# Forty row gathers of an embedding tower: a memset of 480 columns behind each, three in flight, and new orders of the engines' work

## The edit

Behind each gather GpSimd now writes zeros to a tile `rest` of 128 x 480 floats that nothing reads, and the next gather waits until that write is done. Gather k now waits for gather k-3, from the start on, where it waited for k-2 before (the first four excepted). The orders of TensorE, VectorE and ScalarE are other ones. The work in them is the same. The six transposes stood behind 21, 21, 53, 57, 68 and 84 steps in TensorE's order (with 16, 16, 45, 49, 59 and 76 sums) and now stand behind 21, 21, 39, 75, 75 and 82 steps (with 13, 13, 31, 63, 71 and 71 sums).

```diff
-DEEP, LATER = 4, 2
+DEEP, LATER = 0, 3
+REST = 480
...
-    PE = ("cast*2 look*5 cast*1 look*3 step*3 look*5 cast*1 look*4 sum*1 step*4 look*7 sum*2 step*7 sum*4",
-          "look*7 cast*1 look*3 sum*1 step*7 sum*5 look*1 sum*3 look*9 tr*2 step*7 sum*4 step*5 sum*4 step*4",
-          "sum*9 step*4 sum*4 step*4 sum*4 step*4 sum*4 step*4 tr*1 sum*4 step*4 tr*1 sum*4 step*9 sum*6 step*2",
-          "tr*1 step*4 sum*4 step*4 sum*8 step*4 sum*5 step*4 part*1 tr*1 step*4 part*1 step*6 sum*12 step*7",
-          "sum*6 step*4 sum*5 step*6 sum*6 step*4 sum*10 h1*3")
-    DVE = ("hot*10 mult*2 hot*8 mult*2 hot*1 mult*1 hot*4 mult*4 hot*4 mult*1 hot*1 mult*1 hot*4 mult*55",)
-    ACT = ("ids*1 ahot*1 ids*1 ahot*1 ids*1 stack*1 ahot*2 ids*1 stack*1 ahot*2 stack*1 ahot*3 ids*1 stack*1",
-          "ahot*3 stack*3 zsave*1 stack*3 zsave*1 psave*1 stack*1 psave*1 zsave*2")
+    PE = ("cast*2 look*5 cast*1 look*3 step*3 look*4 cast*1 look*5 step*4 sum*3 look*4 cast*1 look*3 sum*4",
+          "step*4 look*4 step*3 look*6 sum*4 step*7 sum*2 look*10 tr*2 step*5 sum*9 step*6 sum*4 step*7 sum*5",
+          "tr*1 step*4 sum*6 step*4 sum*4 step*4 sum*4 step*9 sum*4 step*4 sum*10 step*4 sum*4 step*7 tr*1",
+          "sum*8 tr*1 step*7 tr*1 sum*5 step*4 part*2 step*4 sum*8 step*7 sum*4 step*4 sum*4 step*4 sum*7",
+          "step*6 sum*6 step*4 sum*10 h1*3")
+    DVE = ("hot*10 mult*1 hot*2 mult*1 hot*6 mult*1 hot*1 mult*1 hot*1 mult*1 hot*4 mult*1 hot*1 mult*3 hot*4",
+          "mult*1 hot*1 mult*1 hot*2 mult*55")
+    ACT = ("ids*1 ahot*1 ids*1 ahot*1 ids*1 stack*1 ahot*2 ids*1 stack*1 ahot*2 ids*1 stack*1 ahot*3 stack*1",
+          "ahot*3 stack*4 zsave*1 stack*1 zsave*1 stack*2 psave*2 zsave*2")
...
+        rest = sb("rest", [P, REST])
...
+        rested = sem("rested")
...
             for k in range(TILES * NFG):
                 f, t = divmod(k, TILES)
+                if k:
+                    pool.wait_ge(rested, k)
                 ahead = LANES if k < DEEP else LATER
                 for old in range(max(k - LANES, 0), k - ahead + 1):
                     wait_row(pool, old)
                 pool.indirect_dma_start(
                     out=emb[t][:, f * E:(f + 1) * E], out_offset=None, in_=tables[f],
                     in_offset=bass.IndirectOffsetOnAxis(ap=idx[t][:, f:f + 1], axis=0),
                 ).then_inc(row_landed[k % LANES], 16)
+                pool.memset(rest[:, :], 0.0).then_inc(rested, 1)
```

## What the kernel has to compute

```python
def _L0_rec_ref(inputs, bilinear_matrices):        # inputs [2048, 40, 32], matrices [780, 32, 32]
    iidx, jidx = jnp.triu_indices(num_fields, k=1)
    xi = inputs[:, iidx, :]
    xj = inputs[:, jidx, :]
    return jnp.einsum('bpd,pde,bpe->bp', xi, bilinear_matrices, xj)
...
e = jnp.stack([tbl_0[ids[:, 0]], tbl_1[ids[:, 1]], ...], axis=1)   # 40 tables of 1,000 to 125,000 rows
z = _L0_rec_ref(e, L0_rec_bilinear_matrices)
h = jnp.concatenate([z, dense_ctx], axis=1)
h = jnp.maximum(h @ W_top1 + b_top1, 0.0)          # 796 -> 512
h = jnp.maximum(h @ W_top2 + b_top2, 0.0)          # 512 -> 256
y = h @ W_top3                                     # 256 -> 1
```

## Where the time went without the edit

| what | value |
|---|---|
| median of 3 runs | 138.86 us (137.07 to 139.18) |
| the profiled execution's own time | 138.47 us |
| span of its slowest core (core 1) | 136.7 us |
| spans of the eight cores | 130.9 to 136.7 us |
| core 1: TensorE busy, VectorE busy | 115.0 us (84%), 86.4 us (63%) |
| core 1: 40 gathers, first and last start | 5.9 and 90.2 us |
| cores 0, 7, 3: span, TensorE's longest wait for gathered rows | 130.9 and 4.7 us; 131.2 and 8.4 us; 136.1 and 10.3 us |
| core 0: first and last gather start | 6.2 and 83.8 us |

### Profiler output for the unedited kernel

One profiled execution on the slowest core, in us unless ns is written; L12 is line 12 of the kernel. 1 busy time (PEld: TensorE's weight loads), 2 busy tenths in 40 slices (PEclk: granted clock), 3 DMA queues, 4 the chain that ended last, 5 costly groups with the idle time before them and its releaser, 6 DMA issues.

```text
span 136.7 us, 2915 instructions; the slowest of 8 cores (130.9 to 136.7 us)
## 1 busy us (share of the span) xinstructions
PE 115.0 (84%) x1150; PEld 65.1 (48%) x1150; DVE 86.4 (63%) x104; ACT 43.6 (32%) x70; POOL 40.6 (30%) x44
## 2 busy tenths in 40 slices
PE   0569898899999999999400399999999999999993
PEld 0323445356366744544200155445886455456780
DVE  0198297998479698889810029898560898950311
ACT  2694989799798200010000100110022000011131
POOL 0272065345546343545454535520000000000000
PEclk9999999999999999999985569999999999999999
DMA  3799965223332133302322143335000000000000
GB/s 72 193 276 277 329 170 87 46 53 72 84 86 75 17 86 86 89 23 29 83 77 80 48 91 82 86 103 142 0 0 5 0 0 0 5 2 0 0 0 0
DMA packets 7775, 10.09 MB, mean 74 GB/s; under 512 B 2385, under 2 KB 4946, under 8 KB 7762
## 3 DMA queue, kind: packets, MB, share of 16 engines
q1 hardware_dynamic: 5904, 9.14, 23.8%
q0 software_dynamic: 1280, 0.66, 4.5%
q10 hardware_dynamic: 578, 0.12, 0.5%
HBM read 9.90 MB, written 0.00 MB: 72 GB/s over the span
## 4 chain that ended last, share of the span: by engine, by line
PE 40%; DMA 39%; issue 10%; POOL 6%; ACT 1%; SPq 1%; POOLq 1%; DVE 0%; DVEq 0%; ACTq 0%
DMA emb<-in_tbl,idx 36%; PE t_ps L628 14%; PE z_ps L651 13%; POOL emb L433 6%; PE t_ps L664 5%; PE t_ps L674 3%; DMA idx<-in_ids 3%; PE t_ps L688 2%; PE t_ps L616 1%; PE t_ps L694 1%; POOLq L361 1%; PE z_ps L645 0%; ACT h2t L505 0%; DVE h_sum L553 0%; ACT h1t L503 0%
## 5 line engine op out<-in xcount | busy, mean ns | idle before, releaser
L544 DVE TENSOR_TENSOR prod<-t_ps,x_t 128x1024 f32<-128x1024 f32 (+1 forms) x49 | 54.9, 1165 | 27.5 <-issue 15.8
L433 POOL DMA_INDIRECT emb<-in_tbl,idx x40 | 40.4, 1009 | 50.3 <-DMA emb<-in_tbl,idx 37.5
L628 PE MATMUL t_ps<-x_t,w 32*128 32x256 f32 x420 | 37.9, 402 | 1.4 <-issue 0.9
L628 PEld LDWEIGHTS t_ps<-x_t,w 32*128 32x128 f32 x420 | 27.3, 187 | 18.1 <-issue 17.4
L651 PE MATMUL z_ps<-prod,pick 128*32 128x512 f32 (+1 forms) x248 | 33.3, 549 | 0.3 <-DVE prod L544 0.3
L527 DVE TENSOR_SCALAR hot<-ids_all,ramp 128x1024 f32<-128x1024 f32 x32 | 22.3, 750 | 5.5 <-ACT ids_all L451 4.9
L602 PE MATMUL t_ps<-hot,look 128*32 128x256 f32 x352 | 24.4, 410 | 1.4 <-DMA look<-in_tbl_look 1.0
L602 PEld LDWEIGHTS t_ps<-hot,look 128*32 128x32 f32 x352 | 12.2, 116 | 12.5 <-issue 5.1
L651 PEld LDWEIGHTS z_ps<-prod,pick 128*32 128x32 f32 x248 | 8.6, 109 | 13.8 <-issue 8.8
L469 ACT ACTIVATE hot<-gap,back 128x1024 f32<-128x1024 f32 x12 | 13.8, 1151 | 1.0
L463 ACT ACTIVATE gap<-ids_all,back 128x1024 f32<-128x1024 f32 x12 | 13.8, 1149 | 0.1
(11 more groups left out here) (20 smaller groups left out, 23.1 us busy)
## 6 DMA issues: line engine op xcount, KB each, us to landing
w<-in_w_quads SPq DMA_DIRECT2D x10, 256.0 KB, 3.0
w<-in_w SPq DMA_DIRECT2D x7, 256.0 KB, 2.8
look<-in_tbl_look SPq DMA_DIRECT2D x3, 512.0 KB
look<-in_tbl_look SPq DMA_DIRECT2D x2, 640.0 KB, 11.2
emb<-in_tbl,idx POOLq DMA_INDIRECT x40
w<-in_W_top SPq DMA_DIRECT2D x4, 128.0 KB
w<-in_w_quads SPq DMA_DIRECT2D x3, 128.0 KB, 2.1
w<-in_w_quads SPq DMA_DIRECT2D x2, 192.0 KB, 10.7
```

The source lines that it names most:

```text
L433: pool.indirect_dma_start(out=emb[t][:, f * E:(f + 1) * E], out_offset=None, in_=tables[f], in_offset=bass.IndirectOffsetOnAxis(ap=idx[t][ ...
L544: dve.tensor_tensor(prod[:, o % PRING, :].rearrange("p (two c) -> p two c", two=2)[:, :, 0:s.n * B], t_ps[:, bank:bank + 2, 0:s.n * B], xj ...
L628: i = pe.matmul(t_ps[:, plan.slot["step", k][0], x * B:(x + 1) * B], w[a:a + E, col:col + P], x_t[a:a + E, s.q, :], start=True, stop=True)
```

## Timing with the edit

Change in run time: -4.7%.

The changed kernel takes 131.70 us, the median of 10 runs (130.69 to 133.67), where the kernel before takes 138.52 us (10 runs). The ratio is 0.953 with an interval of 0.947 to 0.959. It is faster by 4.7%, about 6.8 us; the forecast was 127.2 us, and its range ended at 131.5 us. A time is the median of all runs, while a ratio and its interval leave out executions that ran over 1.5% above the fastest of their kernel or with one group of four cores slowed, so the two can differ a little.

What follows compares the result with a forecast made beforehand. The prediction took TensorE's wait for GpSimd's gathers as the limit: span 136.7 - 10.8 (wait) - 1.5 (clock) + 1 (small waits) = 125.4 us, plus 1.8 us of execution time above span, makes 127.2 us; range 123.5 to 131.5 us.

Steps and rivals of the forecast that it cites:

- the wait for gathered rows: TensorE at the fourth transpose: its 10.8 us stand for gathered rows was to go entirely.
- three gathers in flight, spaced by a memset: GpSimd's gathers: one every 1.8 us (0.94 gather, 0.27 issue, 0.5 memset, a little more issue) instead of about 2.2 us.
- The memset, estimated at 0.5 us: GpSimd, behind each gather: 0.5 us, taken from ScalarE's copy of 512 columns (533 ns).
- The 1 us of small waits: TensorE at the third and the last group: about 1 us was to come back as small waits.
- 1.5 us of clock: TensorE after the removed wait: the granted clock, 0.90 for 15 us, was to give back about 1.5 us.
- the fourth transpose standing 18 steps later: TensorE's order: it would reach the fourth transpose, 18 steps later, at about 79 us without a wait.
- that the first stage would stay as it was: Time up to the first transpose: the sum had no term for any change there.
- VectorE's busy share of 63%: VectorE over the span: its 63% busy share was said to speak against a new limit there.
- The rival of the prediction: Gathers take 2.4 us each, TensorE waits some 12 us or more later, about 139 us; slower by over 2%: 0.03.

## Review

### Why the prediction was half right

**Main cause of the gain: the wait for gathered rows is gone.** Before, TensorE stood 10.8 us at the fourth transpose, and the clock fell to 0.70 there. The prediction said that three gathers in flight, spaced by a memset, would come every 1.8 us instead of every 2.2 us and end this wait. They come every 1.73 us after the first stage (2.0 us in it on the slowest core, 1.85 us in the mean from the fifth to the last), and it did. The memset, estimated at 0.5 us, took 0.51 us. With GpSimd's part of the change alone, and the old orders, the kernel took 130.89 us, 0.954 (0.939 to 0.969) of the time before, as the full change does (0.953, 0.947 to 0.959). From the first transpose to the end the slowest core needed 80.4 us instead of 91.0 us; the prediction had 79.7 us (91.0 - 11.3). This stage was right within 0.7 us, in part by luck. The 1 us of small waits that the sum added was not there on the slowest core, so its other terms (10.8 us of wait and 1.5 us of clock) ask for 78.7 us. That is what a core without waits took in the old orders with the new gathers, 78.8 us; the new orders, which have three sums more behind the first transpose, took about 1.6 us longer (80.4 us).

**The new orders were credited with work that they did not do.** The prediction counted on the fourth transpose standing 18 steps later. The new orders alone, with the old gathers, took 138.63 us against 136.72 us before, a ratio of 1.015 (1.002 to 1.028): no gain. In the old orders with the new gathers the rows were there when TensorE came (68 to 71 us), with at most 2.7 us of waiting in all.

**The step that failed: that the first stage would stay as it was.** The forecast was 127.2 us, from a span of 125.4 us; measured were 131.70 us and 129.6 us. The sum has no term for the time up to the first transpose (45.7 us on core 1, the slowest before, the only core that it was made for): the memset was given a length on GpSimd and no cost to VectorE, and VectorE's busy share of 63% was said to speak against a new limit. The share is a mean over the span. In the first 47 us VectorE makes the one-hot tiles that TensorE multiplies by, and the memset slows it: on the slowest core a comparison took 949 ns in the mean instead of 750 ns, and VectorE was busy 19.9 of the 20 us from 20 to 40 us (18.0 us on core 5 in the same orders without the memset, and 15.8 us on core 1 before). The slowest core came to the first transpose at 49.2 us, 3.5 us late; with the 0.7 us above this is all of the 4.2 us by which its span exceeds the sum. Two things make up the 3.5 us:

- The memset's cost to the comparisons. With GpSimd's part of the change alone, in the old orders, no core started slowly, and yet the first transpose came at 47.2 us in the mean, 2.4 us later than on normally started cores before. With no memset at all, in the new orders, it came at 42.6 to 44.4 us on cores 4 to 7 instead of 45.9 to 49.2 us. With twelve one-column memsets in its place the comparisons were back at about 755 ns, and the first transpose came 1.6 us earlier on cores with a normal start and 2.5 us earlier on the slowest starter of each run; the kernel did not gain by it (134.12 against 131.98 us), because the twelve held GpSimd back. In the Trainium skill, the page "SBUF — State Buffer", section "Who interferes with whom", says that VectorE in a mode that uses both ports shares a port pair with GpSimd, and that whoever comes first holds it for its whole instruction while the other is blocked. The trace agrees in that both sides are slowed: comparisons of 1024 columns, 750 ns before, now take up to 1.50 us, though about half of them keep their 750 ns, and the memset of 0.51 us becomes 0.95 us. In which mode the comparisons run no run here shows. The page also exempts VectorE instructions with at most one SBUF input outside those modes; here the products of a PSUM and an SBUF tile kept their time, 1219 ns on core 1 before and 1215 to 1218 ns after.
- A slow start of TensorE that used to be hidden. On three of the eight cores the look matmuls between 13 and 23 us took 565 to 602 ns, on the other five 382 to 402 ns, though the column of the granted clock reads 1.00 for both. The two kinds, core 5 and core 1, by shape (count | busy us, mean ns):

```profile
L609 PE MATMUL t_ps<-hot,look 128*32 128x256 f32 x64 | 7.1, 602 | 0.0
```
```profile
L609 PE MATMUL t_ps<-hot,look 128*32 128x256 f32 x106 | 6.7, 382 | 0.0
```

The three came to the first transpose at 48.0 to 49.2 us, the five at 43.9 to 47.3 us. Before the change one core had such a start and came there at 51.6 us, but it waited only 3.2 us for rows later and ended at 135.0 us, before the 136.7 us of a core that had come at 45.7 us and waited 10.8 us. The wait for rows took in every delay ahead of it. With the wait gone the delay reaches the end. The profile before the change already said so: 135.0 us less those 3.2 us is 131.8 us, far above the 125.4 us of the sum for core 1. What starts a core slow is not known; how the 3.5 us divide exactly between the two is not settled either.

**The small waits that were to come back did, but not on the slowest core.** The prediction allowed 1 us. Three of the five cores with a normal start waited for rows again, 0.6 to 2.1 us; one of them waited 2.0 us at the last transpose, its clock was 0.89 in the 15 us around it, and it spanned 127.8 us. So some normal starters are held by the last rows and slow starters by the first stage, and all end within 2.3 us of each other.

**The rival of the prediction** (three in flight slow each other, 2.4 us a gather, 139 us) did not come about, nor did the danger that it overlooked: with three in flight and no memset, TensorE on cores 0 to 3 runs single matmuls with about 1.6 us of idle time between them while the gathers run, and the kernel takes 172.6 us. Two in flight with the memset take 145.3 us (in the new orders, as the 172.6 us are). Only both together gain.

### What to carry to other kernels

Before a wait is subtracted from a span, ask what it was absorbing: delays ahead of it, and cores that start late, come back as soon as it is gone, and the slowest core sets the time. Filler work on GpSimd is not free: in a stage where VectorE feeds TensorE, look at that stage's busy share (here 19.9 of 20 us), not at the mean over the span (63%). Undo the parts of a change one by one: here the newly planned orders brought nothing, and each half of GpSimd's change (the memset, the third in flight), taken alone with the new orders, made the kernel slower.

### What the runs showed of the hardware that was not expected

Forty gathers of 128 rows with three in flight, issued mostly 1.21 us apart, stalled TensorE and VectorE of cores 0 to 3 (spans of 166.1 to 169.0 us), while cores 4 to 7 with the same program ran undisturbed (122.8 to 124.5 us). At 1.73 us apart no core was stalled, and with the memset behind the last 20 gathers only, the stall of core 3 ended within about 8 us after the memset began. Where the stall comes from, why cores 0 to 3 alone have it, and whether another chip would show it (these runs were all on one) stays open.

Of two ways to fill 0.5 us beside VectorE's comparisons, one memset of 480 columns slows VectorE (from 750 to about 930 ns each in the mean) and twelve of one column slow GpSimd (from 0.42 to as much as 1.35 us), with VectorE nearly untouched (752 to 761 ns).
